# A pass's projection units rotated, the context split moved behind the values, and the regrouped output read six slots later

## The chip, the cores and the metric

The kernel runs on one core of one Trainium2 chip. The metric is device time in microseconds: 1033.23 us as the median of three runs of the kernel before (1030.86 to 1034.68).

## What is computed

Four batches of 256 latent rows (D = 256, 16 heads of 16) attend to 4096 context rows each, then pass a linear-attention layer and a gated feed-forward layer. Cut to what matters here:

```python
x = x + xattn(layernorm(x), ctx, ctx, Wq, bq, Wk, bk, Wv, bv, Wh, bh)
#   Q = q @ Wq.T + bq; K = ctx @ Wk.T + bk; V = ctx @ Wv.T + bv
#   out = softmax(Q K^T / 4) V, per head; out @ Wh.T + bh
x = x + linear_attention(layernorm(x))   # exp features of q and k, causal sums
x = x + ffn(layernorm(x))                # silu(gate) * up, then down
```

## The kernel before

**Passes and slots.** The context of a batch is cut into 8 chunks of 512 rows, one per pass; q counts the passes of all batches (0 to 31). A pass has 16 steps, or slots: 4 context tiles by 4 groups of heads. Each step has four score matmuls (L721, 64 rows of contraction), one exponential on ScalarE (L988, 128x1024) and four value products (L709), two steps behind. TensorE (PE) takes the steps in quads of four: scores of steps 0 and 1, what belongs to slots 0 and 1, scores of 2 and 3, what belongs to slots 2 and 3, then four value products. Only in the first quad of a later batch do two value products come ahead of the second pair of scores.

**Projection units.** Into four slots of each pass, one per quad, goes a unit that projects context: the first and second half of the keys (`project_keys`, six 512-column matmuls, L534) and two pairs of value tiles (`project_values`, L567). All use one PSUM bank, `ps_p`. VectorE (DVE) takes a key half out with two operations (`keys_out`, L1025 and L1027: high part, then low part) and a value pair with one (L1042). Before, the units of pass q were: slots 1 and 5 (3 and 5 in a batch's first pass) both key halves of q+2, slots 9 and 13 the value pairs of q+1. In slot 14 DVE splits the context of q+3 into a high and a low part (`split_ctx`, L1011 and L1013) that the projections read.

**Key round trip.** Scores need the keys with heads spread over partitions. Each half of `kparts` is written to DRAM (`write_keys`, L372, 512 KB); once both have landed (`k_written`), six DMAs of 256 KB read them back as `kstack` (`stack_keys`, L381). PE waits for `kstack` at the start of the pass that uses it. All these DMAs are issued by SyncE (SP), whose program is one list in a fixed order: per pass it stacked the keys of q+1, loaded the context of q+3 (`load_ctx`, L364, once the split before it is done), in a batch's first pass loaded x, wrote and regrouped the attention output, then wrote both key halves of q+2, in pass 6 the queries of the next batch (write and six query-stack DMAs).

**Head and tail.** The stages around the attention (HEAD for the next batch, TAIL for the batch before) are spread over the slots of the running batch by `AT` and `HEAD_AT`; a TAIL_QUADS entry gives a quad and the stages at its places 0, 1, 2 (slots 4*quad+place). A unit goes ahead of the stage in the same slot, so that in every quad it stands between places 0 and 1. The PE stages of the interleaved part share one PSUM bank, `ps_a`: each waits until DVE has taken out the one before (`ready`). The attention output of a batch is taken from PSUM by `o`, transposed and normalised by `oT0` and `oT1` into `y`, written to DRAM in 64-byte pieces (`write_output`, L418), read back regrouped (`regroup_output`, L424), and transposed by `yT` (L589) ahead of the product `wh`. The tail of the last batch runs alone at the end.

**Late weights.** GpSimd issues the loads of the tail's weights as soon as the stack of pass 1 has landed. DVE prepares them (`setup_tail`) at slot 0 of pass 5.

Of the kernel before, what the change touches and what calls it, by code (L numbers as in the profile page):

```python
# [4 lines left out]
FP32 = mybir.dt.float32  # L5
# [10 lines left out]
H = 16  # L16
# [39 lines left out]
KEY_SLOTS = {1: 0, 5: 1}  # L56
KEY_SLOTS_FIRST = {3: 0, 5: 1}
VALUE_SLOTS = {9: 0, 13: 1}
SPLIT_SLOT = 14
# [7 lines left out]
VECTOR_ONLY = ("ln0", "kbd", "qcopy", "qcopy0", "fullmax", "o", "ss0", "ss1", "norm0", "norm1",  # L67
               *(f"gate{k}" for k in range(HB)))
HEAD = ["ln0", "ln0T", "q", "kbd", "max0", "max1", "max2", "max3", "maxT"]
# [5 lines left out]
TAIL_QUADS = [(0, ["o"], [], []), (1, ["oT0"], ["oT1"], []), (3, ["yT"], ["wh"], []), (4, [], ["ln1T"], ["qk0", "ss0"]),  # L75
              (5, ["qk1", "ss1"], ["v"], []), (6, ["norm0"], ["qkT0"], ["norm1"]), (7, ["qkT1"], ["feat0"], []),
              *((8 + i, LINEAR[2 * i:2 * i + 1], LINEAR[2 * i + 1:2 * i + 2], []) for i in range(14)),
# [4 lines left out]
      for name in names}  # L82
TAIL = list(AT)
HEAD_AT = {"ln0": 94, "ln0T": 98, "q": 102, "kbd": 108, "max0": 110, "max1": 114, "max2": 116, "max3": 118,
# [11 lines left out]
         **{f"max{n}": "kbd" for n in range(4)}}  # L96
# [98 lines left out]
def perceiver(nc, x, ctxT, wqT, bq, wkT, bk, wvT, bv, whT, bh, wqkv, bqkv, wout, bout,  # L195
              omega, nodes, weights, wgT, wuT, wdT, out):
    ctx = ExitStack()
    with ctx:
# [116 lines left out]
        def key_slots(p):  # L315

            return KEY_SLOTS if p else KEY_SLOTS_FIRST

# [26 lines left out]
        def _(sp):  # L345
# [21 lines left out]

            def write_keys(c, q, par):

                for j in range(CI):  # L370
                    wait_all((c["k_out"], q * 2 + (j + (2 if c is general else 1))))
                    sp.dma_start(kscr[par][:, j, :, :].rearrange("i p t -> p i t"),  # L372
                                 kparts[:, :, j, :].bitcast(FP32)).then_inc(c["k_written"], 16)
# [149 lines left out]
        def _(pe):  # L523
# [22 lines left out]
            def project_keys(q, j, evicted):  # L546

                pe.wait_ge(fast["ctx_split"], q + 1)
                if j:
                    pe.wait_ge(fast["k_out"], q * 2 + 1)  # L550
                elif evicted:
                    pe.wait_ge(fast["v_ready"], evicted)
# [3 lines left out]
            def project_values(q, pair, evicted):  # L556
# [3 lines left out]
                else:  # L560
                    pe.wait_ge(fast["k_out"], evicted)
# [211 lines left out]
            project_keys(0, 0, 0)  # L773
            products(fast, ["ln0T"], head_of(0))
            project_keys(0, 1, 0)
# [3 lines left out]
            for pair in range(PAIRS):  # L779
                project_values(0, pair, 2)  # L780
                products(fast, [f"max{2 * pair}", f"max{2 * pair + 1}"], head_of(0))
            project_keys(1, 0, PAIRS)
            products(fast, ["maxT"], head_of(0))
            project_keys(1, 1, PAIRS)
# [221 lines left out]
        def _(dve):  # L1006
# [88 lines left out]
            def stage(c, name, clock, alone=False):  # L1095
# [34 lines left out]
                elif name == "kbd":  # L1130

                    for j in range(CI):
                        last = v.tensor_tensor(ksample[:, j, :, :],
# [292 lines left out]
```

## Time and profile before

| | value |
|---|---|
| median of three runs | 1033.23 us |
| profiled execution | 1029.88 us |
| its span in the trace | 1028.2 us |
| PE busy | 875.7 us |
| VectorE busy | 495.9 us |
| ScalarE busy | 547.9 us |
| GpSimd busy | 117.2 us |
| mean granted PE clock | 0.927 of full |
| DMA moved | 117.99 MB |

The profile gives busy time of each engine, the granted clock and the DMA share in slices, and, for each group of instructions, what ended the idle time before it. Times in the trace count from the start of the span. Busy time is an average over stages with different limits, so it is read together with the waits and with a table of stretches, here one per pass.

### The profile page before, as it was taken

The page shows a single profiled execution, that of the slowest core. Times are in us where ns is not written, and L with a number is a line of the kernel's source. Part 1 is how long each engine was busy: PE and PEld are TensorE (multiplying, and loading weights), DVE is VectorE, ACT ScalarE, POOL GpSimd, SP SyncE. Part 2 cuts the span into 40 slices and gives each one's busy share as a digit, 9 for nine tenths or more (in the row PEclk, how much of TensorE's full clock was granted, in tenths as well). Part 3 has the DMA queues.
Part 4 walks back from the last instruction along what each step waited for, and adds up shares of the span by engine and source line. Part 5 has one row for each costly group of instructions (what it writes and reads, how often), then busy time and mean ns, then how long its engine had stood idle before and what let it go on. Part 6 is the DMA issues. An engine that isn't in the chain of part 4 may idle for free.

```text
span 1028.2 us, 20422 instructions
## 1 busy us (share of the span) xinstructions
PE 875.7 (85%) x8611; PEld 605.9 (59%) x8611; DVE 495.9 (48%) x831; ACT 547.9 (53%) x597; POOL 117.2 (11%) x132
## 2 busy tenths in 40 slices
PE   4697998996899997897899997897899999944855
PEld 3465665665566665665566665665566666632644
DVE  6532235463544446763544446763544444524546
ACT  6175777673466664664466664654466665720101
POOL 1052000000411000000411000000421000004300
PEclk9698999998999998998999998998999998976887
DMA  5999988995666666756766666747666665020000
GB/s 168 157 206 235 154 177 155 165 152 122 125 124 124 124 123 104 128 110 124 134 124 122 123 104 125 124 105 134 123 123 109 121 112 73 2 42 0 1 1 13
DMA packets 59281, 117.99 MB, mean 115 GB/s; under 512 B 23152, under 2 KB 30320, under 8 KB 55728
## 3 DMA queue, kind: packets, MB, share of 16 engines
q1 hardware_dynamic: 57392, 112.22, 59.5%
q0 software_dynamic: 1792, 4.40, 1.5%
q8 instruction: 70, 1.15, 0.5%
q14 instruction: 27, 0.22, 0.1%
HBM read 78.84 MB, written 37.75 MB: 113 GB/s over the span
## 4 chain that ended last, share of the span: by engine, by line
PE 63%; DVE 11%; DMA 11%; issue 5%; ACT 4%; POOL 2%; DVEq 2%; SPq 1%; POOLq 0%; ACTq 0%
PE ps_o L709 16%; PE ps_s L721 11%; PE ps_p L534 8%; PE ps_p L567 8%; DMA kscr<-kparts 4%; DMA ctx_raw<-ctxT 3%; ACT probs L988 3%; DMA oscr<-y 3%; PE ps_a L660 2%; PE ps_a L654 2%; PE ps_a L686 2%; PE ps_a L597 2%; DVE ctx_lo L1013 1%; PE ps_a L673 1%; DVE kfeat L1233 1%
## 5 line engine op out<-in xcount | busy, mean ns | idle before, releaser
L988 ACT ACTIVATE probs<-ps_s 128x1024 f32<-128x1024 f32 x512 | 497.0, 1023 | 294.6 <-PE ps_s L721 267.4
L709 PE MATMUL ps_o<-probs,values 128*17 128x256 f32 x4096 | 250.1, 384 | 0.0
L721 PE MATMUL ps_s<-qstack,kstack 64*128 64x256 f32 x2048 | 199.0, 310 | 19.9 <-ACT probs L988 13.4
L721 PEld LDWEIGHTS ps_s<-qstack,kstack 64*128 64x128 f32 x2048 | 141.6, 188 | 109.8 <-ACT probs L988 57.6
L709 PEld LDWEIGHTS ps_o<-probs,values 128*17 128x17 f32 x4096 | 108.1, 98 | 98.8 <-issue 9.6
L1042 DVE TENSOR_TENSOR values<-ps_p,bv_pair 128x512 f32<-128x512 f32 x64 | 44.2, 691 | 100.7 <-PE ps_p L567 100.6
L534 PE MATMUL ps_p<-ctx_hi,wk_hi 128*128 128x512 f32 x128 | 62.5, 488 | 31.5 <-DVE ctx_lo L1013 25.4
L1025 DVE TENSOR_SCALAR kparts<-ps_p,b_heads 128x512 fp32r<-128x512 f32 x64 | 48.1, 751 | 81.1 <-PE ps_p L534 73.2
L567 PE MATMUL ps_p<-wv_hi,ctx_hi 128*128 128x256 f32 x256 | 81.2, 317 | 3.2 <-DVE wv_lo L1013 3.2
L963 ACT ACTIVATE feat<-feat,node_neg 128x512 f32<-128x512 f32 x32 | 23.1, 722 | 105.4 <-DVE feat L1217 105.4
L567 PE MATMUL ps_p<-wv_hi,ctx_lo 128*128 128x256 f32 x256 | 74.6, 292 | 1.2 <-issue 1.2
L567 PE MATMUL ps_p<-wv_lo,ctx_hi 128*128 128x256 f32 x256 | 74.4, 291 | 0.0
L922 POOL TENSOR_TENSOR kfeat<-feat,half_mask 128x256 f32<-128x256 f32 x64 | 43.4, 699 | 231.5 <-ACT feat L963 231.5
L892 POOL TENSOR_TENSOR rstd<-veps,half_power 128x2 f32<-128x2 f32 x12 | 8.4, 696 | 475.9 <-DVE veps L1055 475.9
L1221 DVE TENSOR_TENSOR amat<-ps_a,causal 128x384 f32<-128x384 f32 x48 | 26.6, 555 | 67.5 <-PE ps_a L661 67.5
L567 PEld LDWEIGHTS ps_p<-wv_hi,ctx_hi 128*128 128x128 f32 x256 | 51.0, 199 | 9.2 <-DVE wv_lo L1013 3.6
L534 PE MATMUL ps_p<-ctx_lo,wk_hi 128*128 128x512 f32 x128 | 55.3, 432 | 0.0
L534 PE MATMUL ps_p<-ctx_hi,wk_lo 128*128 128x512 f32 x128 | 55.2, 431 | 0.0
L567 PEld LDWEIGHTS ps_p<-wv_hi,ctx_lo 128*128 128x128 f32 x256 | 51.2, 200 | 1.6 <-issue 1.4
L567 PEld LDWEIGHTS ps_p<-wv_lo,ctx_hi 128*128 128x128 f32 x256 | 51.1, 199 | 0.0
L534 PEld LDWEIGHTS ps_p<-ctx_hi,wk_hi 128*128 128x128 f32 x128 | 26.2, 205 | 41.8 <-DVE ctx_lo L1013 28.3
L1027 DVE SCALAR_TENSOR_TENSOR kparts<-ps_p,b_heads,kparts 128x512 fp32r<-128x512 f32 x64 | 48.1, 751 | 4.8
(209 smaller groups left out, 995.5 us busy)
## 6 DMA issues: line engine op xcount, KB each, us to landing
kstack<-kscr SPq DMA_DIRECT2D x192, 256.0 KB, 9.4
kscr<-kparts SPq DMA_DIRECT2D x64, 512.0 KB, 8.3
ctx_raw<-ctxT SPq DMA_DIRECT2D x32, 512.0 KB, 13.5
qstack<-qscr SPq DMA_DIRECT2D x24, 128.0 KB, 5.2
qscr<-qparts SPq DMA_DIRECT2D x4, 512.0 KB, 3.2
xh<-x SPq DMA_DIRECT2D x4, 256.0 KB, 11.5
xs<-x SPq DMA_DIRECT2D x4, 256.0 KB, 13.8
oscr<-y SPq DMA_DIRECT2D x8, 128.0 KB, 7.2
```

The source lines that it names most:

```text
L534: last = mm(ps_p[:, :], w[:, k, j * P:(j + 1) * P], a[:, k, :], start=(k == 0 and n == 0), stop=(k == CI - 1 and n == 2))
L567: last = mm(ps_p[:, t * D:(t + 1) * D], a[:, k, rows], w[:, k, :], start=(t == 0 and k == 0 and n == 0), stop=(k == CI - 1 and n == 2), sk ...
L597: last = mm(bank[:, t * n:(t + 1) * n], xT[:, k, t * P:(t + 1) * P], w[:, k, col:col + n], start=k == 0, stop=k == CI - 1)
L709: last = mm(ps_o[32 * j:32 * j + DH + 1, g * S:(g + 1) * S], values[par][:, i, head_of_step(g, j), :], prob[:, j * S:(j + 1) * S], start=b ...
L721: last = mm(ps_s[s % 2][:, j * S:(j + 1) * S], kstack[par][rows, u, i * P:(i + 1) * P], queries[rows, u, :], start=True, stop=True)
L922: pool.tensor_tensor(kfeat[:, p % 2, k, :], feat[:, p % 2, 1, :], half_mask[:, k:k + 1].to_broadcast([P, S]), ALU.mult).then_inc(c["kfeat" ...
L963: nc.scalar.activation(feat[:, p % 2, :, :], feat[:, p % 2, :, :], ACT.Exp, bias=node_neg[:, :]).then_inc(c["acted"], 1)
L988: nc.scalar.activation(probs[n % AHEAD][:, :], ps_s[n % 2][:, :], ACT.Exp, scale=float(DH) ** -0.5).then_inc(fast["exp_done"], 1)
L1025: v.tensor_scalar(kparts[:, 0, j, :], ps_p[:, :], bias, None, ALU.add)
L1027: v.scalar_tensor_tensor(kparts[:, 1, j, :], ps_p[:, :], bias, kparts[:, 0, j, :].bitcast(FP32), ALU.add, ALU.subtract).then_inc(c["k_out" ...
L1042: v.tensor_tensor(values[q % 2][:, 2 * pair:2 * pair + 2, :, 0:DH].rearrange("p t h d -> p (t h) d"), ps_p[:, :].rearrange("p (n d) -> p n ...
L1221: last = v.tensor_tensor(amat[:, n % GH, :], bank[:, 0:3 * P], causal[:, :], ALU.mult)
```

## The change

The units of a pass are rotated. The second key half of q+1 is now made in slot 1 of pass q (slot 3 of a batch's first pass), the values of q+1 in slots 5 and 9, the split of q+3 in slot 10, and the first key half of q+2 in slot 13. SP's list follows: context load, write of the second half, stack, and at the pass's end the write of the first half of q+2. In the tail `o` and `oT0` go to slots 1 and 3, `oT1` to 4, `yT` from slot 12 to 17, and the stages up to `feat0` two quads on; the linear-attention stages fill quads 10 to 21, three each in quads 11, 15 and 19. The head's sampled keys (`kbd`) are formed in two halves.

```diff
-KEY_SLOTS = {1: 0, 5: 1}
-KEY_SLOTS_FIRST = {3: 0, 5: 1}
-VALUE_SLOTS = {9: 0, 13: 1}
-SPLIT_SLOT = 14
+SECOND_SLOT, SECOND_SLOT_FIRST = 1, 3
+VALUE_SLOTS = {5: 0, 9: 1}
+FIRST_SLOT = 13
+SPLIT_SLOT = 10
...
-HEAD = ["ln0", "ln0T", "q", "kbd", "max0", "max1", "max2", "max3", "maxT"]
+HEAD = ["ln0", "ln0T", "q", "kbd0", "max0", "max1", "kbd1", "max2", "max3", "maxT"]
...
-TAIL_QUADS = [(0, ["o"], [], []), (1, ["oT0"], ["oT1"], []), (3, ["yT"], ["wh"], []), (4, [], ["ln1T"], ["qk0", "ss0"]),
-              (5, ["qk1", "ss1"], ["v"], []), (6, ["norm0"], ["qkT0"], ["norm1"]), (7, ["qkT1"], ["feat0"], []),
-              *((8 + i, LINEAR[2 * i:2 * i + 1], LINEAR[2 * i + 1:2 * i + 2], []) for i in range(14)),
+LINEAR_AT = [(quad, place) for quad in range(10, 22) for place in ((0, 1, 2) if quad in (11, 15, 19) else (0, 1))]
+TAIL_QUADS = [(0, [], ["o"], [], ["oT0"]), (1, ["oT1"], [], []), (4, [], ["yT"], []), (5, ["wh"], [], []),
+              (6, ["ln1T"], ["qk0", "ss0"], []), (7, ["qk1", "ss1"], ["v"], []), (8, ["norm0"], ["qkT0"], ["norm1"]),
+              (9, ["qkT1"], ["feat0"], []),
+              *((quad, *([name] if k == place else [] for k in range(3)))
+                for name, (quad, place) in zip(LINEAR, LINEAR_AT)),
...
-HEAD_AT = {"ln0": 94, "ln0T": 98, "q": 102, "kbd": 108, "max0": 110, "max1": 114, "max2": 116, "max3": 118,
+HEAD_AT = {"ln0": 94, "ln0T": 98, "q": 102, "kbd0": 110, "max0": 112, "max1": 114, "kbd1": 114, "max2": 116, "max3": 118,
...
-            write_keys(fast, 1, 1)
+            write_key_half(fast, 1, 1, 0)
...
                     q = b * NCH + p
-                    if q + 1 < B * NCH:
-                        stack_keys(fast, q + 1, 1 - p % 2, (fast["scores"], q * STEPS) if q else None)
                     if q + 3 < B * NCH:
                         load_ctx(fast, NCH, q + 3)
+                    if q + 1 < B * NCH:
+                        write_key_half(fast, q + 1, 1 - p % 2, 1)
+                        stack_keys(fast, q + 1, 1 - p % 2, (fast["scores"], q * STEPS) if q else None)
                     if p == 0 and b:
                         load_x(fast, b - 1,
...
-                    if q + 2 < B * NCH:
-                        write_keys(fast, q + 2, p % 2)
...
                         stack_queries(fast, b + 1, qstacks[(b + 1) % 2])
+                    if q + 2 < B * NCH:
+                        write_key_half(fast, q + 2, p % 2, 0)
...
-                keys = key_slots(p)
-                if s in keys and q + 2 < B * NCH:
-                    project_keys(q + 2, keys[s], (q + 1) * PAIRS)
+                if s == second_slot(p) and q + 1 < B * NCH:
+                    project_keys(q + 1, 1)
                 if s in VALUE_SLOTS and q + 1 < B * NCH:
-                    project_values(q + 1, VALUE_SLOTS[s], min(q + 3, B * NCH) * 2)
+                    project_values(q + 1, VALUE_SLOTS[s])
+                if s == FIRST_SLOT and q + 2 < B * NCH:
+                    project_keys(q + 2, 0)
```

DVE's list follows PE's: `keys_out` and `fast_values_out` in the same slots. The set-up ahead of pass 0 makes only the first key half of pass 1.

## Rows read from the trace of the kernel before

**Rows 1.** The page's first part: engine, busy us, share, instructions.

```profile
PE 875.7 (85%) x8611; PEld 605.9 (59%) x8611; DVE 495.9 (48%) x831; ACT 547.9 (53%) x597; POOL 117.2 (11%) x132
```

**Rows 2.** Stretches, one per pass: length, busy time by engine, PEclk, DMA share, GB/s.

```profile
44.42:67.47 23.05, 21.90 (x214) 14.04 (x214) 8.43 (x11) 15.49 (x16) 3.49 (x5) 0.82 0.93 207
67.47:86.77 19.30, 19.30 (x234) 12.78 (x230) 4.50 (x7) 15.51 (x16) 15.36 (x31) 1.00 1.03 207
86.77:114.86 28.09, 22.35 (x233) 14.41 (x230) 7.00 (x9) 15.62 (x16) 0.00 (x0) 0.88 0.94 224
114.86:134.84 19.98, 19.33 (x233) 12.76 (x230) 6.17 (x8) 15.52 (x16) 0.00 (x0) 1.00 0.93 175
...
154.97:175.26 20.29, 19.30 (x233) 12.74 (x230) 9.69 (x24) 15.53 (x16) 0.99 (x2) 1.00 0.85 158
175.26:201.44 26.18, 23.74 (x247) 15.79 (x243) 12.49 (x20) 15.84 (x16) 0.41 (x1) 0.93 0.86 163
201.44:223.84 22.40, 21.06 (x245) 13.78 (x241) 14.06 (x19) 15.85 (x16) 0.00 (x0) 1.00 0.93 153
223.84:257.47 33.63, 25.44 (x253) 17.55 (x250) 11.90 (x30) 15.41 (x16) 0.30 (x1) 0.85 0.70 126
257.47:289.00 31.53, 28.41 (x266) 18.64 (x262) 17.94 (x28) 15.52 (x17) 12.24 (x4) 0.95 0.58 110
...
369.11:393.38 24.27, 24.27 (x278) 17.10 (x274) 10.60 (x23) 15.52 (x16) 0.30 (x1) 1.00 0.72 131
```

**Rows 3.** PE's waits, whole span: line, awaited, us in total, times, longest.

```profile
PE ps_p L534 <- DVE ctx_lo L1013: 25.4, 14, 4.2
PE ps_a L589 <- DMA y<-oscr: 18.6, 3, 7.6
...
PE ps_a L643 <- DVE xT L1121: 2.5, 3, 1.1
```

**Rows 4.** Timeline of a first-batch key unit: start us, us, engine, line, operation.

```profile
116.20 0.50 PE L534 MATMUL ps_p<-ctx_hi,wk_hi 128*128 128x512 f32 x1 [0.65 <-DVE ctx_lo L1013]
...
117.01 0.39 PE L534 MATMUL ps_p<-ctx_hi,wk_hi 128*128 128x512 f32 x1
...
118.73 0.75 DVE L1027 SCALAR_TENSOR_TENSOR kparts<-ps_p,b_heads,kparts 128x512 fp32r<-128x512 f32 x1
```

**Rows 5.** Issue and landing of one stack, and landing of a lone key write (276.0).

```profile
L381 SPq DMA_DIRECT2D kstack<-kscr x6: 320/420/421, 224.1 to 226.3; - x6
...
DMA to landing us min/median/max: 4.2/8.6/12.7
...
DMA to landing us min/median/max: 2.7/2.7/2.7
```

**Rows 6.** The same for the stack of pass 2, beside the late weight loads.

```profile
L381 SPq DMA_DIRECT2D kstack<-kscr x6: 319/620/1387, 68.1 to 72.1; - x6
...
DMA to landing us min/median/max: 9.5/11.9/14.2
```

**Rows 7.** Timeline of a pass 6, where the split is late.

```profile
397.42 0.69 DVE L1011 CAST ctx_hi<-ctx_raw 128x1024 fp32r<-128x1024 f32 x1
...
399.46 0.79 PE L534 MATMUL ps_p<-ctx_hi,wk_hi 128*128 128x512 f32 x1 [4.20 <-DVE ctx_lo L1013]
...
400.08 0.69 DVE L1013 TENSOR_TENSOR x_lo<-ps_a,x_hi 128x512 fp32r<-128x512 f32 x1
...
400.48 0.63 PE L534 MATMUL ps_p<-ctx_lo,wk_hi 128*128 128x512 f32 x1
```

**Rows 8.** Timeline of the first pass of the second batch (from 223.84): keys and output round trip.

```profile
229.29 0.75 DVE L1027 SCALAR_TENSOR_TENSOR kparts<-ps_p,b_heads,kparts 128x512 fp32r<-128x512 f32 x1
...
235.09 6.92 SPq L418 DMA_DIRECT2D oscr<-y  x2
...
245.22 0.36 SPq L424 DMA_DIRECT2D y<-oscr  x1
...
248.54 1.09 PE L589 MATMUL ps_a<-ident,y 128*128 128x128 f32 x4 [7.65 <-DMA y<-oscr]
```

More of the change, by code:

```diff
@@ L95 @@
          **{f"gu{k}": f"gate{k - 2}" if k >= 2 else "ln2T" for k in range(HB)},
-         **{f"max{n}": "kbd" for n in range(4)}}
+         **{f"max{n}": f"kbd{n // ST}" for n in range(4)}}
 class Signals(dict):
@@ L313, in bank_of, with second_slot @@
             return ps_s[k // 2][:, k % 2 * 512:(k % 2 + 1) * 512]
-        def key_slots(p):
-            return KEY_SLOTS if p else KEY_SLOTS_FIRST
+        def second_slot(p):
+            return SECOND_SLOT if p else SECOND_SLOT_FIRST
         def head_of(b):
@@ L366, in load_ctx, with write_key_half @@
                              ).then_inc(c["ctx_in"], 16)
+            def write_key_half(c, q, par, j):
+                wait_all((c["k_out"], q * 2 + (j + (2 if c is general else 1))))
+                sp.dma_start(kscr[par][:, j, :, :].rearrange("i p t -> p i t"),
+                             kparts[:, :, j, :].bitcast(FP32)).then_inc(c["k_written"], 16)
             def write_keys(c, q, par):
                 for j in range(CI):
-                    wait_all((c["k_out"], q * 2 + (j + (2 if c is general else 1))))
-                    sp.dma_start(kscr[par][:, j, :, :].rearrange("i p t -> p i t"),
-                                 kparts[:, :, j, :].bitcast(FP32)).then_inc(c["k_written"], 16)
+                    write_key_half(c, q, par, j)
             def stack_keys(c, q, par, used=None):
@@ L544, in project, with project_keys @@
                     last.then_inc(c["v_proj"], 1)
-            def project_keys(q, j, evicted):
+            def project_keys(q, j):
                 pe.wait_ge(fast["ctx_split"], q + 1)
@@ L550, in project_keys, with project_values @@
                     pe.wait_ge(fast["k_out"], q * 2 + 1)
-                elif evicted:
-                    pe.wait_ge(fast["v_ready"], evicted)
+                elif q:
+                    pe.wait_ge(fast["v_ready"], q * PAIRS)
                 for part in range(CI):
                     project(fast, ("k", j, part), q, q % 2)
-            def project_values(q, pair, evicted):
+            def project_values(q, pair):
                 if pair:
@@ L560, in project_values @@
                 else:
-                    pe.wait_ge(fast["k_out"], evicted)
+                    pe.wait_ge(fast["k_out"], q * 2 + 2)
                 hi, lo = ctx_hi[q % 2], ctx_lo[q % 2]
@@ L772, in _ @@
             mm(ps_a[:, 0:2 * CI], ident_heads, b_rows[:, :], start=True, stop=True).then_inc(b_turned, 1)
-            project_keys(0, 0, 0)
+            project_keys(0, 0)
             products(fast, ["ln0T"], head_of(0))
-            project_keys(0, 1, 0)
+            project_keys(0, 1)
             pe.wait_ge(setup_dve, 3)
@@ L1129, in stage @@
                                                       ALU.add, ALU.subtract)
-                elif name == "kbd":
-                    for j in range(CI):
-                        last = v.tensor_tensor(ksample[:, j, :, :],
-                                               kparts[:, 0, j, 0:SAMPLE].bitcast(FP32).unsqueeze(1).to_broadcast([P, H // 2, SAMPLE]),
-                                               head_mask[:, :].unsqueeze(2).to_broadcast([P, H // 2, SAMPLE]), ALU.mult)
+                elif kind == "kbd":
+                    last = v.tensor_tensor(ksample[:, n, :, :],
+                                           kparts[:, 0, n, 0:SAMPLE].bitcast(FP32).unsqueeze(1).to_broadcast([P, H // 2, SAMPLE]),
+                                           head_mask[:, :].unsqueeze(2).to_broadcast([P, H // 2, SAMPLE]), ALU.mult)
                 elif kind == "max":
@@ L1282, in _ @@
                 ).then_inc(setup_dve, 1)
-            stage(fast, "kbd", head_of(0))
             split_ctx(fast, 1, 1)
@@ L1286, in _ @@
                 fast_values_out(0, pair)
+                stage(fast, f"kbd{pair}", head_of(0))
                 for n in (2 * pair, 2 * pair + 1):
@@ L1290, in _ @@
             stage(fast, "maxT", head_of(0))
-            keys_out(fast, 1, 1)
             split_ctx(fast, 2, 0)
@@ L1322, in fast_slot @@
                     setup_tail()
-                keys = key_slots(p)
-                if s in keys and q + 2 < B * NCH:
-                    keys_out(fast, q + 2, keys[s])
+                if s == second_slot(p) and q + 1 < B * NCH:
+                    keys_out(fast, q + 1, 1)
                 if s in VALUE_SLOTS and q + 1 < B * NCH:
                     fast_values_out(q + 1, VALUE_SLOTS[s])
+                if s == FIRST_SLOT and q + 2 < B * NCH:
+                    keys_out(fast, q + 2, 0)
                 for name, clock in stages_at(b, p * STEPS + s):
```

7 lines of the change are left out of this document (3 added, 4 removed).

## Prediction, made before the changed kernel was built or run

> **What bounds the kernel now.** I read the page first: TensorE (PE) is busy for 875.7 of 1028.2 us [rows 1], so the time is PE's work plus its waits. I then cut the span at the first score matmul of each pass (L721); that gives 32 passes, and the table of stretches shows what each holds [rows 2]. The first batch's passes carry no tail work. An undisturbed one is 19.30 us, with PE busy for all of it; the first batch as a whole runs from 44.42 to 223.84, which is 179.4 us. Passes of later batches carry the tail of the batch before: the shortest shown is 24.27 us, the one with the regroup wait 33.63, the one after it 31.53. PE's waits come next [rows 3]: 25.4 us (14 times) for the low half of the context split ahead of the first key unit, 18.6 us (3 times) for the regrouped output. The change aims at both.
>
> What decides here is how far the key round trip is from being late. Keys leave PE, are evicted by VectorE (DVE), written to DRAM and read back as a stack of six DMAs. In the undisturbed order the stack of pass q+1 is issued at the start of pass q, since the keys were made a pass earlier. The 224.1 issue landed 12.7 us after the last of the six was issued at 226.3, so at 239.0, 14.9 us after the first [rows 5]; its pass began at 257.47. No pass waits for it today.
>
> **The change, part by part.** *1. The second key half is made in the pass that must also fetch the stack.* Its chain runs from the pass start to the next pass's first score. In the pass that begins at 114.86 the unit starts at 116.20 after a wait of 0.65, so it is due 0.7 us after the pass start; its two evictions end at 118.73+0.75=119.48, 3.3 us after its first matmul [rows 2, 4]. A lone key write lands in 2.7 us [rows 5], and the stack takes 14.9 us. The sum is 0.7+3.3+2.7+14.9=21.6, with the queue's reactions 21.7 us. The rows show no second way round it: the stack is issued only when both halves are written, and the score wait names it. A later batch's pass of 24.27 us or more hides 21.7 us. The first batch's 19.3 us does not: PE stands 2.4 us at each pass end.
>
> That wait has a second price. Length less PE's busy time gives PE's idle time of a pass: 5.7 us (two waits) at 86.77, 2.4 at 175.26 and 3.1 at 257.47, where the granted clock averages 0.88, 0.93 and 0.95, which is a stretch at 1.2 GHz in each; at 114.86, with 0.65 idle, it stays at 1.00, 2.4 GHz [rows 2]. At the lower level a 512-column key matmul takes 0.63 us in place of 0.39 [rows 4, 7]; six of them are at most 6x0.24=1.4 us more, of which I take 1.3 with the scores ahead, inside the chain. So the period is 21.7 us at full clock and 23.0 at a half-clock start. I take 22.8.
>
> *First batch, pass by pass* (before, then after): pass 0, 23.05 to 25.8. The second half moves to slot 3 there, about 3.6 us into the pass (an estimate: two score pairs of 0.7 us and a wait for the exponentials), at half clock (PEclk 0.82), so keys are out at +8.1, written at +10.8, stacked at +25.7. Pass 1, 19.30 to 29. GpSimd's late weight loads start when stack 1 has landed. They lengthened the 68.1 issue of stack 2 to 72.1+14.2=86.3, 18.2 us in place of 14.9 [rows 6]. They now start at the beginning of pass 1, ahead of the key write and through the whole stack: 23.0 plus 3.3 for the stack, plus an estimated 2 to 3 for the write and the last large loads. Pass 2, 28.09 to 22.8 (both its waits go). Passes 3 and 4, 20.0 and 20.1 (154.97 less 134.84, where the stretch from 114.86 ends) to 22.8 each. Pass 5, 20.3 to 24: the tail's weight preparation stands in DVE's queue ahead of the eviction, 1.4 us by the key write that it delayed before (estimate). Pass 6, 26.18 to 23.5: its 2.4 us wait for the split goes, and its natural length is then about 23.7. Pass 7, 22.40 to 26.7: SyncE's queue (SP) in pass 6 now holds stack 7, then the query write, its wait, six query-stack DMAs, the first-half write and the context load, and only then the second half; the write lands some 11 us into pass 7 rather than 6.7, and the stack 14.9 later. Sum: 2.75+9.7-5.3+2.8+2.7+3.7-2.7+4.3=+18 us.
>
> *2. The split behind the values.* From slot 14 to slot 10 of the same pass, its buffer's first reader a whole pass later. The context load is issued after the first-half write (slot 13 of the pass before), behind at most the tail of a stack, and is in by about +3 us. So DVE doesn't wait for it, nor PE for DVE. Per later batch that frees 2.4 us in pass 1 plus 1.3 of half clock; three batches make -11. In pass 6 the split ran from 397.42 and held the key unit until 399.46 (wait 4.20), and the cut of ln2T's output behind it until 400.77 [rows 7]. Without it that cut ends near 398.8; PE, after ln2T and a key unit of 1.4 us, is there at 396.7 and waits 2.1 us for it ahead of gu0. So 2.1 of the 4.2 go, less 0.8 because a key eviction (1.5 us) now stands ahead of the wout work where a value eviction (0.69) did: -1.3, in two batches. Together -14 us.
>
> *3. The regrouped output.* Here the move by six slots meets a moved queue. SP issues the output write behind the stack in pass 0, and the stack now waits for the second key half. In before the evictions of slot 3 ended at 229.29+0.75, 6.2 us into the pass [rows 8]; +2.7 gives a stack issue at +9.0 and a landing at +23.9. The DMA rings serve it in order: the write issued at 235.09 had landed only at 245.22, when the read back was issued, 6.2 us after the stack (239.0), and the read took 3.3 us more (248.54) [rows 5, 8]. After the change: +23.9+6.2+3.3=+33.4, less about 1 because the context load no longer stands between. PE would finish pass 0 at about +22 (21.1 of work plus 1 for oT1, which now follows oT0 with no projection unit between); the stack holds it to +24.0. It reaches yT behind scores and a key unit at +26.7 and waits 5.7 us. Waits in passes 0 and 1 beyond the work: 2.9+5.7=8.6, against 6.2 on average before [rows 3]: +2.4, three times, +7 us. The six slots are used up by the later start.
>
> *4. Three stages in quads 11, 15 and 19.* A stage in a third place follows scores alone, no projection unit, and all share one PSUM bank. Its forerunner's eviction stands behind a key eviction of 1.5 us in slot 13. In before qk0 was the one such stage: it waited 2.5 us in 3 cases [rows 3]. I take 1.0 for each of nine: +9. Everything else in the tail is the same work in other quads, at nothing: the units between places one and two still cover the bank's eviction (if they didn't, each would cost that 0.8). The last batch's pass 6 gains a key unit of 1.4, half of it under a wait: +1.
>
> Sum: 18-14+7+9+1=+21 us. Profiled execution before: 1029.88 (span 1028.2 plus 1.7 around it), hence 1051. The median of the runs, 1033.23, lies 3.3 above it, so I forecast a median of **1054 us**. Bounds: the chain at full clock and the loads costing no more than before take 9 us off; third places between 0.5 and 1.2, and the pass-7 queue between 2 and 6, give 6 either way; more contention in pass 1 adds 4.
>
> A rule of the Trainium skill speaks against part 1. "DMA: Bandwidth & Descriptors", section "Anatomy of one DMA", puts a DMA at about 2.0 us plus bytes over 436 GB/s; by that the 1.5 MB of a stack would be an estimated 5.6 us, not 14.9. The section "Queues, rings and completion order" of the page adds that completion is not in issue order per engine. By that rule the chain would be 12.4 us and nothing would wait; the trace disagrees on the duration, with its 14.9.
>
> **Rivals.** *A. Slower, milder:* the same chain binds, but the clock stays up behind the shorter waits and the weight loads don't collide: 1054-9-3=1042. For it: waits of 0.65 to 1 us left the clock at 1.00. Against it: all waits near 2.4 us didn't. *B. The output write slips in among the stack's transfers:* then y is back by about +12.2+4+3=+20 (4 is an estimate: the 6.2 after the stack, less 2 for the loads between) and yT waits for nothing; 5.7 us plus 2 of half clock go, three times: 1054-23=1031, no change. Against it: the write landed 6.2 us after the stack, though issued 4 us before it. *C. The other side: the stack is hidden.* A stack's time would have to be its queue neighbours' and not its own, so that alone it takes under 12 us: then the chain is under 19 us, first-batch waits vanish, and with them 18+about 12 us of old waits and half clock; y comes back with it by pass 1, -23. 1054-18-12-23=1001 us, faster. It decides from a stack of 12.5 us (19.3 less 6.7). Against it: the stack issued at 224.1 had only the xs and context loads behind it and still took 14.9, and the key writes ahead of it had landed. It is also where the skill's figure would lead. *D. More than forecast:* each chain link in the later batches' shortest pass (24.27) is stretched by DVE's tail stages by over 2.5 us, and it waits too: three passes a batch at 1.5, plus clock, 1068.
>
> **Chances.** Forecast 0.60 (1046 to 1062); A 0.19; B 0.07; C 0.05; D 0.09. The range reaches over A's middle and most of D: 1040 to 1066. Within 0.5% of 1033.2 (1028 to 1038.4), about what a measurement of this kernel can tell from no change, lies B and a little of A: 0.09; faster 0.06; slower 0.85.
>
> **What would show it.** Step 1: a wait of PE L721 for kstack, 2 to 3 us at the ends of first-batch passes, and a first batch near 197 us; wrong if those passes stay near 19.3. Step 2: no wait of L534 for ctx_lo; about 2 us of L673 for x_lo in pass 6. Step 3: L589 still waits for y, 5 to 6 us three times, early in pass 1. Step 4: new waits of L654 and L660 for DVE, about nine. The prediction is wrong as a whole if the stack, alone in the queue, lands in 12 us or if PE never waits for it.

## The result, and the profile after

The changed kernel takes 1044.54 us (median of four runs, 1044.14 to 1046.69) against 1032.05 us for the kernel before: ratio 1.0128, 95% interval 1.0103 to 1.0153. It is slower, as forecast, but by 12.5 us where I had worked out 21. The profiled execution has a span of 1042.8 us, against 1028.2.

The first part of the page and its clock row of after:

```profile
PE 867.7 (83%) x8611; PEld 596.9 (57%) x8611; DVE 496.4 (48%) x831; ACT 549.6 (53%) x597; POOL 115.8 (11%) x132
...
PEclk9688899998999999999899999999899999986888
```

PE issues the same 8611 matmuls in 8.0 us less busy time than in [rows 1]: it ran less at the lower clock. The span grew by 14.6 all the same, so PE stood idle for 22.6 us more. The table of stretches, one per pass, says where (length, busy time by engine, PEclk, DMA share, GB/s); it answers to [rows 2]:

```profile
48.23:74.34 26.11, 21.27 (x212) 13.92 (x212) 8.13 (x10) 15.49 (x16) 0.00 (x0) 0.87 0.68 120
74.34:107.85 33.51, 20.78 (x228) 13.56 (x228) 6.28 (x8) 15.63 (x16) 18.90 (x35) 0.82 0.85 174
...
132.01:154.49 22.48, 20.82 (x228) 13.45 (x228) 6.21 (x8) 15.63 (x16) 0.00 (x0) 0.92 0.75 135
154.49:176.27 21.78, 19.37 (x228) 12.78 (x228) 9.07 (x19) 15.52 (x16) 0.71 (x1) 1.00 0.79 144
176.27:199.68 23.41, 20.82 (x228) 13.39 (x228) 9.26 (x17) 15.63 (x16) 0.69 (x1) 0.93 0.74 134
199.68:222.89 23.21, 21.88 (x240) 14.65 (x240) 9.35 (x14) 15.75 (x16) 0.00 (x0) 1.00 0.76 141
222.89:253.12 30.23, 21.07 (x240) 13.96 (x241) 15.64 (x20) 15.86 (x16) 0.00 (x0) 0.88 0.83 165
253.12:277.83 24.71, 21.79 (x236) 14.16 (x236) 9.78 (x23) 15.52 (x16) 0.00 (x0) 0.93 0.64 99
277.83:312.40 34.57, 29.52 (x260) 18.91 (x260) 16.56 (x30) 15.63 (x16) 8.72 (x3) 0.90 0.67 120
...
418.80:449.72 30.92, 26.38 (x280) 18.93 (x276) 22.02 (x39) 17.85 (x24) 1.40 (x2) 1.00 0.65 118
```

The first batch runs from 48.23 to 253.12: 204.9 us, where before had 179.4. The second and third take 228.3 and 228.8 (to 481.40 and 710.22, where their last passes end) in place of 235.2 and 233.0; the fourth, up to its last pass, 191.0 in place of 193.1. So the first batch lost 25.5 us, the later ones won 13.2, the set-up lost 3.8 (the first scores came at 48.23, not 44.42) and the stretch from the last pass on won 1.5: together 14.6. PE's waits name the loser; they answer to [rows 3] (line, awaited, us in total, times, longest):

```profile
PE ps_s L729 <- DMA kstack<-kscr: 43.0, 11, 12.7
PE ps_a L597 <- DMA y<-oscr: 15.4, 3, 5.3
...
PE ps_s L729 <- ACT probs L996: 7.1, 17, 0.9
...
PE ps_a L668 <- DVE feat L1224: 5.1, 6, 0.9
PE ps_a L681 <- DVE x_lo L1021: 4.5, 2, 2.3
...
PE ps_p L542 <- DVE ctx_lo L1021: 2.2, 1, 2.2
```

The wait for ctx_lo fell from 25.4 us to 2.2, that for the regrouped output only from 18.6 to 15.4, and 43.0 us of waiting for the stack are new. One first-batch pass shows the chain, as [rows 4] did its first links (timeline: start, us, engine, line, operation):

```profile
154.51 0.74 PE L729 MATMUL ps_s<-qstack,kstack 64*128 64x256 f32 x8 [1.66 <-DMA kstack<-kscr]
...
155.18 0.50 PE L542 MATMUL ps_p<-ctx_hi,wk_hi 128*128 128x512 f32 x1
...
157.71 0.75 DVE L1035 SCALAR_TENSOR_TENSOR kparts<-ps_p,b_heads,kparts 128x512 fp32r<-128x512 f32 x1
...
158.49 0.36 SPq L374 DMA_DIRECT2D kscr<-kparts  x1
...
161.26 2.89 SPq L388 DMA_DIRECT2D kstack<-kscr  x6
...
176.29 0.74 PE L729 MATMUL ps_s<-qstack,kstack 64*128 64x256 f32 x8 [2.41 <-DMA kstack<-kscr]
```

The same stack's six issues (durations in ns, start of the first and the last) and the time from an issue to its landing:

```profile
L388 SPq DMA_DIRECT2D kstack<-kscr x6: 302/410/429, 161.3 to 163.7; - x6
...
DMA to landing us min/median/max: 4.3/8.7/12.5
```

The key unit starts 0.7 us after the first score, and its evictions end at 158.46 (157.71 plus 0.75). The write takes 2.8 us (158.49 to 161.26) and the stack 15.0 (163.7+12.5 is 176.2). The next pass's first score follows at 176.29: 21.8 us from score to score. The forecast had 21.7 for a pass at full clock. And the first pass of the second batch, which answers to [rows 8]:

```profile
259.44 0.75 DVE L1035 SCALAR_TENSOR_TENSOR kparts<-ps_p,b_heads,kparts 128x512 fp32r<-128x512 f32 x1
260.22 0.36 SPq L374 DMA_DIRECT2D kscr<-kparts  x1
262.96 3.14 SPq L388 DMA_DIRECT2D kstack<-kscr  x6
...
266.61 11.54 SPq L425 DMA_DIRECT2D oscr<-y  x2
...
277.85 0.74 PE L729 MATMUL ps_s<-qstack,kstack 64*128 64x256 f32 x8 [1.96 <-DMA kstack<-kscr]
...
282.21 0.36 SPq L431 DMA_DIRECT2D y<-oscr  x1
```

The output write is issued at 266.61 and has landed at 282.21, 4.4 us after the stack let PE go; its two issues alone hold SP's queue for 11.54 us, against 6.92 in [rows 8].

### The profile page after: what moved, and what is told of

Its sections match the earlier page's. It is cut to its first block, busy times and chain, and to the rows that moved or that the text cites. A ratio compares the mean times of both kernels' runs of the same rounds, so it can differ in the third digit from the quotient of the medians.

```text
span 1042.8 us, 20426 instructions
## 1 busy us (share of the span) xinstructions
PE 867.7 (83%) x8611; PEld 596.9 (57%) x8611; DVE 496.4 (48%) x831; ACT 549.6 (53%) x597; POOL 115.8 (11%) x132
## 4 chain that ended last, share of the span: by engine, by line
PE 50%; DMA 21%; DVE 14%; issue 5%; SPq 3%; ACT 2%; DVEq 2%; POOL 2%; POOLq 0%; ACTq 0%
PE ps_o L717 12%; DMA kstack<-kscr 10%; PE ps_s L729 9%; PE ps_p L542 6%; PE ps_p L575 6%; DMA oscr<-y 5%; DMA kscr<-kparts 5%; PE ps_a L668 2%; SPq L388 2%; DVE kfeat L1240 2%; DVE kparts L1035 2%; PE ps_a L694 2%; DVE kparts L1033 2%; PE ps_a L662 2%; ACT probs L996 2%
## 5 line engine op out<-in xcount | busy, mean ns | idle before, releaser
L717 PE MATMUL ps_o<-probs,values 128*17 128x256 f32 x4096 | 254.4, 388 | 0.5 <-issue 0.5
L717 PEld LDWEIGHTS ps_o<-probs,values 128*17 128x17 f32 x4096 | 109.5, 99 | 99.2 <-issue 12.7
L930 POOL TENSOR_TENSOR kfeat<-feat,half_mask 128x256 f32<-128x256 f32 x64 | 40.7, 656 | 222.0 <-ACT feat L971 222.0
L1228 DVE TENSOR_TENSOR amat<-ps_a,causal 128x384 f32<-128x384 f32 x48 | 26.7, 556 | 72.1 <-PE ps_a L669 72.1
L897 POOL TENSOR_TENSOR rnorm<-ss,half_power 128x32 f32<-128x32 f32 x8 | 44.6, 5585 | 32.9 <-DVE ss L1211 32.9
## 6 DMA issues: line engine op xcount, KB each, us to landing
xs<-x SPq DMA_DIRECT2D x4, 256.0 KB, 12.5
oscr<-y SPq DMA_DIRECT2D x8, 128.0 KB, 13.8
```

Source lines behind the costliest of these rows:

```text
L717: last = mm(ps_o[32 * j:32 * j + DH + 1, g * S:(g + 1) * S], values[par][:, i, head_of_step(g, j), :], prob[:, j * S:(j + 1) * S], start=b ...
L897: pool.tensor_tensor(rnorm[:, n, :], ss[:, n, :], half_power[:, n, :], ALU.pow).then_inc(c["powered"], 1)
L930: pool.tensor_tensor(kfeat[:, p % 2, k, :], feat[:, p % 2, 1, :], half_mask[:, k:k + 1].to_broadcast([P, S]), ALU.mult).then_inc(c["kfeat" ...
L1228: last = v.tensor_tensor(amat[:, n % GH, :], bank[:, 0:3 * P], causal[:, :], ALU.mult)
```

## The experiments

Two theories. *K, the key chain:* the rotation makes the second key half in the pass that must also fetch the stack; 21.7 us and more don't fit into the first batch's passes, and in a batch's first pass the output write comes behind the late stack. *L, the layout:* the new places of the tail's stages and SP's list cost by themselves. Ratios are to the kernel before; each kernel was timed beside it. Passes are counted from 0 in each batch.

**Each half of the change alone.** First the new places without the rotation. The edit gives the kernel before the new LINEAR_AT and TAIL_QUADS:

```diff
-TAIL_QUADS = [(0, ["o"], [], []), (1, ["oT0"], ["oT1"], []), (3, ["yT"], ["wh"], []), (4, [], ["ln1T"], ["qk0", "ss0"]),
...
+TAIL_QUADS = [(0, [], ["o"], [], ["oT0"]), (1, ["oT1"], [], []), (4, [], ["yT"], []), (5, ["wh"], [], []),
...
```

> The kernel before with the new places of the tail's stages alone: units, split and SyncE's list as before the change. My step 3 says the move by six slots would have been enough in the old list: the regrouped output landed 22.4 to 24.7 us after the start of a batch's first pass there, and yT in slot 17 comes at about +23, so the wait of 18.6 us in three passes falls to 0 to 4 in all, with less half clock behind it. The wait for ctx_lo in the passes at 257, 490 and 722 (2.4 each) goes too, since wh's normalisation no longer stands ahead of the split. Stages in third places cost 0.4 to 0.9 each, nine times. Total 1006 to 1016 us. Rival (the layout is what made the change slower): 1035 or more.

Measured 994.50 us, ratio 0.9631 (0.9603 to 0.9659): 37 us faster. It is below the expected range. PE's waits of this kernel:

```profile
PE ps_p L537 <- DVE ctx_lo L1016: 20.1, 10, 4.4
PE ps_s L724 <- ACT probs L991: 11.5, 24, 0.9
...
PE ps_s L724 <- DMA kstack<-kscr: 2.5, 1, 2.5
```

The wait of the interleaved yT for y is off this list of the longest (0.84 us is left, once). What I had priced too low is what goes with a wait: passes 0 and 1 of the later batches take 51.1, 49.3 and 49.0 us together where before had 65.2, 63.0 and 62.3. That is 13 to 14 us each, for 5.3 to 7.7 us of yT's wait, 2.4 of the split's, and two stretches at 1.2 GHz (10.2 and 3.4 us in the first case, PEclk 0.85 and 0.95 in [rows 2]). As for the tail's places, theory L falls (SP's list is that of before here). Then the rotation with the old places:

```diff
-TAIL_QUADS = [(0, [], ["o"], [], ["oT0"]), (1, ["oT1"], [], []), (4, [], ["yT"], []), (5, ["wh"], [], []),
...
+TAIL_QUADS = [(0, ["o"], [], []), (1, ["oT0"], ["oT1"], []), (3, ["yT"], ["wh"], []), (4, [], ["ln1T"], ["qk0", "ss0"]),
...
```

> The other part alone: units, split, SyncE's list and the halves of the sampled keys as after the change, the tail's stages in the places of before. Theory K (the rotation starts the stack, and the output write behind it, about 10 us later): yT, in slot 12 again and some 17 us into a batch's first pass, meets output that comes back at +30 to +33, so its wait is 12 to 16 us in each of three passes where before had 5 to 8; the first batch is at 203 to 207 us. Total 1050 to 1075 us, and the two parts of the change have opposite signs: the layout about -37 as measured, the rotation +20 to +45 on its own. Rival (the parts add up, rotation = after less layout alone = +50 whatever the layout): 1078 to 1086.

Measured 1068.76 us, ratio 1.0377 (1.0319 to 1.0436), within the expectation. Its waits:

```profile
PE ps_a L594 <- DMA y<-oscr: 43.5, 3, 15.4
PE ps_s L726 <- DMA kstack<-kscr: 31.0, 7, 8.3
```

Three waits of 13 to 15.4 us for the output, as expected, and a first batch of 202.1 us (203 to 207 expected). So the change holds two parts of opposite sign and like size, -37 and +39 us on their own. They don't add up to the +12.5 of both: with the new places the rotation costs 50 us (994.50 to 1044.54), with the old ones 39, and on top of the rotation the new places win 24 to 26 us in place of 37. In the rotated order they shorten the waits for the output by 28 us (43.5 to 15.4), while PE now also waits some 2 us for the stack at the end of each later batch's first pass.

**Where the rotation costs.** The units, the split's slot and SP's list of before for passes 0 to 7, those of after from pass 8:

```diff
+OLD = 8
+def units(q):
+    p = q % NCH
+    if q < OLD:
+        keys = {1: 0, 5: 1} if p else {3: 0, 5: 1}
+        return {**{s: ("k", q + 2, j) for s, j in keys.items() if q + 2 < B * NCH},
+                9: ("v", q + 1, 0), 13: ("v", q + 1, 1)}
...
```

> The first batch's passes (0 to 7) keep the unit order, the split slot and SyncE's list of before; from pass 8 on everything is as after the change. Theory K (the key chain: the second half made in the pass that must also fetch the stack, 21.7 us and more, is too long for first-batch passes of 19 to 22 us): the first batch, 204.9 us in after, returns to 179 to 181 us and PE's waits of L729 for kstack in it go; the later batches keep what they gained (228 us against 235 and 233 in before), and the ninth pass, whose stack can be issued at once, waits less for the regrouped output. Total 1012 to 1021 us. Rival L (the new layout of the tail and SyncE's list cost by themselves, in whatever batch): the total stays at 1038 to 1045.

Measured 1011.38 us, ratio 0.9806 (0.9775 to 0.9837), just below the expected range. The first batch takes 180.6 us (from 47.0 to 227.6). The ninth pass, whose stack can start at once, and the one after it take 19.9 and 27.6 us against 24.7 and 34.6 in after: 11.8 us of the gain is there. Passes 2 to 5 and 7 of the second batch are as in after to 0.1 us, pass 6 is 1.0 us longer, and the third and fourth batch take 228.6 and 190.4 us as in after (228.8 and 191.0). So of the 34 us between the two spans 24 are the first batch and 12 the two passes behind it; the rest comes to a small loss. Theory L, with 1038 to 1045, falls; SP's list was not run apart from the units that it follows.

**Half the chain.** As after, but each half's three stack DMAs wait only for that half's write:

```diff
...
-                        write_key_half(fast, q + 1, 1 - p % 2, 1)
-                        stack_keys(fast, q + 1, 1 - p % 2, (fast["scores"], q * STEPS) if q else None)
+                        used = (fast["scores"], q * STEPS) if q else None
+                        stack_half(fast, q + 1, 1 - p % 2, 0, used)
+                        write_key_half(fast, q + 1, 1 - p % 2, 1)
+                        stack_half(fast, q + 1, 1 - p % 2, 1, used)
```

> As after, but the three stack DMAs of the first key half are issued as soon as their buffer is free at the start of the pass, and only the other three wait for the second half. Theory K: what is left behind the second half is its write (queued behind three DMAs, so landed about 10 us into the pass) and three DMAs of about 8.6 us in all, so the stack lands at +18 to +19.5 and first-batch passes are 19.5 to 20.5; the first batch falls from 204.9 to about 183 to 188. The output write then follows a stack that lands near +19 in the first pass of a batch, so the wait of yT falls from about 5 us to 0 to 2. Total 1010 to 1020 us. Rival L: no more than a few us of change, 1038 to 1045.

Measured 1026.07 us, ratio 0.9945 (0.9926 to 0.9964): 18 us of after's loss are back, less than expected. Passes 2 to 6 of the first batch take 22.2, 21.0, 19.3, 20.7 and 21.8 us in place of 24.2, 22.5, 21.8, 23.4 and 23.2: the way K says, though only the third is within the 20.5 us that I expected at most, and the first batch is at 189.8 us (183 to 188 expected). But pass 1 still waits 15.4 us for its stack, and in the third and fourth batch yT still waits 5.4 and 5.1:

```profile
PE ps_s L736 <- DMA kstack<-kscr: 30.9, 8, 15.4
PE ps_a L604 <- DMA y<-oscr: 10.5, 2, 5.4
```

The second is a thing I had missed. At the end of those batches the eviction of the first key half (slot 13 of pass 7) stands in VectorE's queue behind maxT, which takes 5 to 6 us there, and the split; so its write is issued 3.4 us into the next pass, and the stack can't begin early.

**The stack's 15 us.** (The rings of these texts are the queues of the core's 16 DMA engines; a piece is one contiguous run of bytes that a DMA moves.) The same kernel as after with rows of kscr 64 bytes further apart, so that the pieces are 2 KB:

```diff
-        kscr = [scratch(f"kscr{i}", [2, CI, P, CH], FP32) for i in range(2)]
+        kscr = [scratch(f"kscr{i}", [2, CI, P, CH + 16], FP32)[:, :, :, 0:CH] for i in range(2)]
```

> As after, but the rows of kscr in DRAM are spaced by 64 bytes more, so that a stack moves in pieces of 2 KB in place of 16 KB; the bytes and the partitions written are the same. If a stack takes 14.9 us because of the size of its pieces: context loads and key writes in 2 KB pieces took about 1.4 us of the rings for 0.5 MB, so a stack would take 5 to 7 us, no pass would wait for it, and the total would be 1000 to 1012 us. If it is the 16 adjacent partitions that each of its six DMAs writes: 14 to 16 us as before, and the total stays at 1042 to 1048 us. The latter is what I hold likelier (0.6).

Measured 1052.37 us, ratio 1.0211 (1.0174 to 1.0248), 4 us above the 1042 to 1048 expected if the pieces don't matter. One stack's issues and landings (issue durations in ns, first and last issue; us to landing):

```profile
L388 SPq DMA_DIRECT2D kstack<-kscr x6: 545/598/601, 139.4 to 142.5; - x6
...
DMA to landing us min/median/max: 4.7/9.4/12.6
```

142.5+12.6 is 15.7 us after 139.4: the size of the pieces isn't it. The issues are longer (598 ns against 420) and the stack by 0.7 us; the first batch takes 209.8 us, 4.9 more than in after. Then the same bytes onto more partitions at a time: the two parts of a half that lie one behind the other go as one DMA onto 32 partitions, so that a stack is four DMAs in place of six:

```diff
...
-        kscr = [scratch(f"kscr{i}", [2, CI, P, CH], FP32) for i in range(2)]
+        kscr = [scratch(f"kscr{i}", [CI, 2, P, CH], FP32) for i in range(2)]
...
-                    for n in range(SLOTS):
+                    for n, parts in ((0, 1), (1, 2)):
                         row = j * ROWS + SHIFT + n * DH
-                        sp.dma_start(kstack[par][row:row + DH, :, :].bitcast(FP32),
-                                     kscr[par][KEY_PART[n], j].rearrange("(d h) t -> d h t", d=DH)
+                        sp.dma_start(kstack[par][row:row + parts * DH, :, :].bitcast(FP32),
+                                     kscr[par][j, 0:parts].rearrange("i p t -> (i p) t")
+                                     .rearrange("(d h) t -> d h t", h=HALF)
```

> As after, but a stack is four DMAs in place of six: for each half one onto 16 partitions and one, of twice the bytes, onto 32 adjacent partitions (its two parts lie one behind the other in DRAM now). The bytes are the same. If a DMA's time goes with the bytes per partition written, because few partitions limit it (6 x 2.1 us plus 2.3 before), a stack takes 4 x 2.1 plus 2.3 = 10.7 us: the chain is 17.4 us and the waits for kstack at first-batch pass ends go except those beside the late loads and the queries (12.7 and 9.2 in after, to be 5 to 9 and 2 to 5); the output write follows 4.3 us earlier, so yT waits 0 to 1.5 in place of 5.1. Total 1005 to 1018 us. Rival (a stack's time goes with its bytes, 1.5 MB at 105 GB/s): 14 to 15.5 us as before, total 1041 to 1048.

Measured 1006.70 us, ratio 0.9761 (0.9718 to 0.9804), 38 us below after. One stack of it, and its waits:

```profile
L388 SPq DMA_DIRECT2D kstack<-kscr x4: 319/420/421, 143.5 to 144.8; - x4
...
DMA to landing us min/median/max: 4.3/7.4/10.0
...
PE ps_a L598 <- DMA y<-oscr: 12.4, 3, 4.4
PE ps_s L730 <- DMA kstack<-kscr: 10.8, 3, 6.8
```

The stack lands at 144.8+10.0=154.8, 11.3 us after 143.5 (10.7 expected). Undisturbed first-batch passes are back at 19.3 us, the first batch takes 174.7, and what is left of the wait for the stack stands in passes 1, 2 and 7 (6.8, 0.8 and 3.3). That settles the forecast's main step: the same units in the same slots cost nothing in an undisturbed first-batch pass when the chain is 3.7 us shorter. One part of the expectation failed: yT still waits 3.8 to 4.4 us, where I had put 0 to 1.5. PE had been held at the pass end as well, and came to yT about 2.4 us sooner too.

**The late loads.** After, with GpSimd's loads started when the stack of pass 3 has landed:

```diff
-            pool.wait_ge(fast["k_stacked"][1], STACKED)
+            pool.wait_ge(fast["k_stacked"][1], 2 * STACKED)
```

> As after, but GpSimd issues the tail's late weight loads when the stack of pass 3 has landed, not that of pass 1. If they are what makes PE wait 12.7 us at the end of pass 1 (10 us more than its neighbours' 1.7 to 2.6): that wait falls to 2 to 4 us, and one of 10 to 13 appears at the end of pass 3, since the stack there then shares the rings with them; the total moves by less than 4 us, 1041 to 1048. Rival (pass 1 waits for another reason, such as the late first write of pass 0): the 12.7 stay where they are.

Measured 1044.79 us, ratio 1.0132 (1.0075 to 1.0189), as after. Its passes 1 to 4 (columns as above):

```profile
72.46:95.83 23.37, 19.37 (x230) 12.78 (x230) 6.21 (x8) 15.52 (x16) 0.00 (x0) 0.98 0.76 134
95.83:119.49 23.66, 22.07 (x230) 14.52 (x230) 6.21 (x8) 15.63 (x16) 0.00 (x0) 0.87 0.75 152
119.49:146.63 27.14, 19.37 (x230) 12.79 (x230) 6.21 (x8) 15.52 (x16) 19.34 (x35) 0.93 0.93 190
146.63:173.03 26.40, 22.14 (x230) 14.37 (x230) 10.22 (x20) 15.63 (x16) 0.72 (x1) 0.88 0.90 213
```

Pass 1 falls from 33.51 to 23.37 us; pass 3 rises to 27.14 and pass 4 to 26.40, from 22.48 and 21.78. The wait of 12.7 us at the end of pass 1 is down to 4.0, and two of 7.8 and 4.3 at the ends of passes 3 and 4 take its place. The cost is the loads' and moves with them; it came in two parts, where I expected one.

**The order of the output write.** After, with the write ahead of the stack in SP's list:

```diff
                         write_key_half(fast, q + 1, 1 - p % 2, 1)
+                        if p == 0 and b:
+                            write_output(fast, tail_of(b - 1))
                         stack_keys(fast, q + 1, 1 - p % 2, (fast["scores"], q * STEPS) if q else None)
...
-                        write_output(fast, tail_of(b - 1))
                         regroup_output(fast, b - 1)
```

> As after, but in a batch's first pass SyncE issues the output write ahead of the stack. Theory (the rings serve in the order of issue, so the output came back 6 to 9 us after the stack, at about +32): the write now waits for oT1 (about +11) and is in by +15; the stack is issued at +12 to +13 in place of +9.7 and lands at +27 to +28, so PE waits 4.5 to 6 at the end of the first pass where it waited 2 to 2.4; the read back lands 1 to 3 us after the stack, at +29 to +31, and yT waits 0 to 2 in place of 5.1. Total 1039 to 1045. Rival B (the transfers interleave, and the order in the list doesn't matter): yT still waits 5, or the stack is no later.

Measured 1040.84 us, ratio 1.0109 (1.0081 to 1.0136). From a first pass (it began at 477.29):

```profile
487.61 1.35 SPq L425 DMA_DIRECT2D oscr<-y  x2
489.07 4.08 SPq L388 DMA_DIRECT2D kstack<-kscr  x6
...
493.66 0.47 SPq L431 DMA_DIRECT2D y<-oscr  x1
...
505.94 1.22 PE L730 MATMUL ps_s<-qstack,kstack 64*128 64x256 f32 x8 [6.27 <-DMA kstack<-kscr]
```

yT waits for nothing now, and PE waits 6.05 to 6.27 us for the stack where it waited 2.0 to 2.4. With nothing in flight ahead of them the two issues take 1.35 us of SP's time in place of 11.54, and the read back goes out at 493.66, 6.05 us after the first of them, with the stack's issues in between. The order in the list decides, as step 3 had it, and either order leaves one of the two late. The time can't be told from after's: its interval (1.0081 to 1.0136) overlaps with that of after, and in the profiled executions 5.5 of the 5.9 us between them lie in the first batch, which this edit doesn't touch.

**What is left in the faster half.** The kernel with the new layout alone still waited 4.2 us for the split in two passes 6. ln0 goes from slot 94 to 90:

```diff
-HEAD_AT = {"ln0": 94, "ln0T": 98, ...
+HEAD_AT = {"ln0": 90, "ln0T": 98, ...
...
```

> The kernel with the new tail layout alone (994.5 us), and the next head's first normalisation, ln0, in slot 90 in place of 94, ahead of wout's work on VectorE and not between it and the split. In that kernel the key unit at the start of two passes 6 waited 4.20 us for ctx_lo: the split, 1.9 us, stood behind 2.9 us of ln0. If so the wait falls to 1 to 2 us and the half clock behind it (6.8 us long, twice) goes: 3 to 4.5 us in each of the two passes, 986 to 989 us. Rival (the wait is for the split's own place, behind wout's normalisation): 993 to 996.

Measured 987.38 us, ratio 0.9574 (0.9519 to 0.9628), as expected. The two waits are 1.24 us each in place of 4.20, and the two passes 32.0 and 30.5 us in place of 35.4 and 35.5. With the four-DMA stack on top:

> The kernel with the new tail layout alone and ln0 in slot 90 (987.4 us), with the same four DMAs a stack. No pass waits for the stack there, except about 1.4 us once; what a shorter stack can give is the first batch's fuller rings (splits waiting for context, 11 us of idle in passes 1 to 5) and, in the second batch, 3 us of wait for the regrouped output: 975 to 984 us. Rival (the first batch's waits are the late loads' alone): 985 to 988.

Measured 970.42 us, ratio 0.9420 (0.9378 to 0.9461), 4.6 us below the expected range. Of the gain, 11.6 us are in the first batch (178.8 to 167.1) and 6.9 in the second. In passes 2 to 7 of before the DMA share was 0.85 to 0.94 where it is shown [rows 2], so 3.7 us less per stack were probably worth more there than I took; no run takes this apart. This is the version to keep.

## Why the prediction was right, and where its terms were off

*What bounds it, and the chain (step 1)* held, link by link: 21.8 us at full clock. Pass 0 was 26.1 for 25.8, pass 2 24.2 for 22.8, passes 3 to 6 22.5, 21.8, 23.4 and 23.2 for 22.8, 22.8, 24.0 and 23.5. Two terms were too small. *Pass 1*, 33.5 for 29: the loads lengthened not only the stack (18.0 us, as in [rows 6]) but the key write ahead of it, from 2.7 us to 10.6 (issued at 79.3, landed at 89.9), where I had taken 2 to 3 for it. How the loads' cost falls on the passes differs between executions, though: in the kernel with the old places and in the one with the output write first, whose first batches run the same lists, pass 1 took 28.6 and 29.8 us and pass 2 26.8 and 25.4. Passes 0 to 2 together took 81 to 84 us in all three, for a forecast of 77.6. *Pass 7*, 30.2 for 26.7: the write landed 13.8 us into the pass, not 11, and the stack took 16.1. The first batch lost 25.5 us for a forecast 18 (with the first batches of those two kernels, 202.1 and 199.4 us, it would be 20 to 25.5). *The clock's price* was of the right kind and not as regular: behind waits of 2.4 and 2.6 us the next pass has PEclk 0.93 or 0.92, behind another of 2.6 (at the end of the pass that starts at 176.27) and one of 1.7 it stays at 1.00.

*The split (step 2)* was worth more than forecast: ctx_lo left PE's waits, as said. Pass 6 fell from 35.5 and 35.1 us to 30.9 twice, where I gave it 1.3. I had the 2.1 us for x_lo right (2.27 and 2.26, in the row of L681), and missed that the clock stayed at full behind a wait of that length there: PEclk is 1.00 in the stretch from 418.80. In before 6.8 us of half clock followed the 4.2.

*The regrouped output (step 3)*: the mechanism and the waits are as forecast, 1.96 to 2.38 us for the stack and 5.03 to 5.25 for y (forecast 2.0 and 5.7). The sum behind them was not: I called it +7, while passes 0 and 1 with the freed split came to 59.3, 59.7 and 59.4 us against 65.2, 63.0 and 62.3, so -12 in all for the two steps in these passes, where I had -4. The step that was mis-sized is that I weighed waits against waits and let the clock behind yT's wait cancel. In before each of these pass pairs had two low stretches (10.2 and 3.4, or 6.8 and 3.4 us), in after the later ones have one of 6.8.

*Third places (step 4)*: waits of 0.85, 0.81 and 0.85 us in the three places of a batch, for 1.0 each:

```profile
334.65 0.75 DVE L1035 SCALAR_TENSOR_TENSOR kparts<-ps_p,b_heads,kparts 128x512 fp32r<-128x512 f32 x1
335.31 0.80 DVE L1224 TENSOR_SCALAR feat<-ps_a,clip_most,clip_least 128x512 f32<-128x512 f32 x1
...
336.17 0.70 PE L668 MATMUL ps_a<-feat,kfeat 128*128 128x256 f32 x2 [0.85 <-DVE feat L1224]
```

feat's eviction stands behind the key's, as said. In the kernel with the layout alone, where slot 13 holds a value pair with its one eviction, the same places wait 0.24 us or not at all. Two terms I hadn't. Waits of the scores for ScalarE fell from 13.4 us to 7.1; why is open, since they are 11.5 with the layout alone and 15.6 with the rotation alone. And pass 7 of the second and third batch, which I had put at nothing, grew from 30.2 us to 31.7 in every kernel with the rotation, not with the layout alone. The set-up's 3.8 us were not in the sum either; some of it is spread between executions (the other kernels with either set-up began their first scores between 44.5 and 48.7).

*Luck in the number.* The span grew by 14.6 us for a worked-out 21, but that is what is left of larger errors of opposite sign: the first batch was 7.5 us worse than forecast and the set-up 3.8, while the later batches came out at -13.2 in place of +3 and the stretch from the last pass on at -1.5. The direction and the chain behind it were foreseen; the closeness was not earned term by term.

*The rivals:* A's number, 1042, is the nearest to the result, but for another reason: the first batch was worse than forecast and the later ones better. B (the output write slips in) is refuted by after itself, where the write landed 4.4 us behind the stack, and by the order experiment; C (the stack's time is its neighbours') by every stack of after, which take 14.5 us or more with an emptier queue. D didn't come: at the ends of the later batches' passes 2 to 6 the next stack had landed 1.9 to 6.1 us early.

On the figure of the Trainium skill's page "DMA: Bandwidth & Descriptors", section "Anatomy of one DMA": it is a fit for one DMA issued from GpSimd, and my estimate of 5.6 us took from it a single DMA of a stack's bytes, where SP issues six. The 15.0 us measured are 2.7 times that, and the size of the pieces is not why. With 2.0 us for each of six DMAs, one behind the other, the same figure would give an estimated 15.6 us; but that is not the reason either, as the query stack shows (last section). Completion out of order played no part: of the 347 DMAs that SP issued in after, all but two of 1 KB in the set-up landed in the order of issue.

## What to carry to other kernels

Before a producer is moved closer to its consumer, add up the whole round trip (unit, eviction, write, read back) and hold it against the shortest stretch in which it will have to run, not against the average one. When a transfer is made later, look at what stands behind it in the same issuing list: here the output write inherited the stack's delay, and the gain of the better layout went to pay for it. Where a change has two parts, run each alone, and don't expect them to add up: here -37 and +39 us hid in a +12.5.

## What the runs showed of the hardware

Six DMAs of 256 KB, each onto 16 adjacent partitions, landed about 2.1 us apart and took 15.0 us in all; in pieces of 2 KB in place of 16 KB they took 15.7 us. The same bytes in four DMAs, two of them joined onto 32 partitions, took 11.3 us. Fewer DMAs could have done that too, if each had a fixed cost on the rings. Against it stands the query stack of after, six DMAs of 128 KB, each also onto 16 adjacent partitions:

```profile
L417 SPq DMA_DIRECT2D qstack<-qscr x6: 303/420/421, 224.3 to 226.5; - x6
...
DMA to landing us min/median/max: 3.1/4.4/5.3
```

The first lands after 3.1 us and the last 7.5 us after the first issue (226.5+5.3 less 224.3), so about 0.9 us apart in place of 2.1: with half the bytes for each partition the time for one more DMA more than halves, which leaves at most 0.9 us for a fixed cost. And a read of 256 KB onto 128 partitions lands sooner (3.0 us) than the first DMA of a stack does (4.3 us); in the list of the DMA issues of after (KB each, median us to landing):

```profile
y<-oscr SPq DMA_DIRECT2D x4, 256.0 KB, 3.0
```

So the time goes with the bytes for each partition written, and the number of partitions written at a time is the cause as far as these rows go; no kernel changed it with the number of DMAs held.

The small-piece write (64 bytes a piece) can hold its issuing queue: two issues took 11.54 us of SP's time behind a whole stack and 1.35 us with nothing in flight. That full rings are the reason is argued, not shown. And PE's clock after a wait was not as regular as I had it: waits of 2.4 and 2.6 us were followed by 1.2 GHz in some passes of after and not in others.
